# Sign work in four halves, weight sums behind the evacuations, and a contiguous copy of the keys

**Profile.** The page is one execution under the profiler, slowest core; times in us unless marked ns, Lnnn a source line. Parts: engine busy times, 40 slices in busy tenths (PEclk is TensorE's granted clock), DMA queues, the critical chain, the costliest instruction groups (busy, mean ns, idle before and its releaser), DMA issues.

```text
span 2863.5 us, 53148 instructions; the slowest of 8 cores (2842.4 to 2863.5 us)
## 1 busy us (share of the span) xinstructions
PE 2757.0 (96%) x16602; PEld 1551.7 (54%) x16602; DVE 1966.8 (69%) x3335; ACT 1361.2 (48%) x2285; POOL 515.4 (18%) x548
## 2 busy tenths in 40 slices
PE   5799999899899999999999999999999999999999
PEld 2466666556566667667666544444444444444444
DVE  3488888875566656567666477777777777666565
ACT  1556666564233233323333357777766555633331
POOL 1011111110000000000000245456454443100000
PEclk8999999999999999999999999999999999999999
DMA  9777777576766666466556613333321113645453
GB/s 229 144 182 180 184 184 181 136 158 176 254 190 185 188 200 192 140 177 203 173 165 182 249 56 100 97 118 96 100 87 40 49 52 89 166 127 130 130 133 92
DMA packets 433821, 423.41 MB, mean 148 GB/s; under 512 B 268932, under 2 KB 314116, under 8 KB 431752
## 3 DMA queue, kind: packets, MB, share of 16 engines
q1 hardware_dynamic: 423560, 394.84, 47.8%
q0 software_dynamic: 9984, 25.17, 5.5%
HBM read 303.77 MB, written 108.02 MB: 144 GB/s over the span
## 4 chain that ended last, share of the span: by engine, by line
PE 76%; DMA 8%; DVE 6%; issue 4%; ACT 3%; SPq 2%; DVEq 0%; POOL 0%; ACTq 0%; POOLq 0%
PE P L1332 14%; PE P L1339 14%; PE P L1128 12%; PE P L1224 11%; PE P L1281 11%; PE P L1158 5%; PE P L1110 3%; PE P L1169 2%; DMA prep<-dT 2%; DMA prep<-uT 2%; PE P L1070 2%; DMA Wq<-qT 1%; DMA wm<-wmod 1%; DMA gring<-wmod 1%; ACT Eb L2231 1%
## 5 line engine op out<-in xcount | busy, mean ns | idle before, releaser
L1224 PE MATMUL P<-PJ,hid 128*128 128x512 bf16 x2048 | 449.9, 379 | 1.3 <-ACT hid L2298 1.3
L2298 ACT ACTIVATE hid<-P,fcb_s 128x256 bf16<-128x256 f32 x512 | 214.8, 471 | 444.8 <-PE P L1128 444.8
L1339 PE MATMUL P<-D,Ap 128*128 128x512 fp8e4 x1792 | 387.0, 379 | 0.0
L1224 PEld LDWEIGHTS P<-PJ,hid 128*128 128x128 bf16 x2048 | 199.1, 98 | 234.7 <-issue 3.8
L1339 PEld LDWEIGHTS P<-D,Ap 128*128 128x128 f16 x1792 | 175.3, 98 | 211.6 <-issue 0.4
L874 POOL TENSOR_TENSOR va<-mv,epsc 128x1 f32<-128x1 f32 x96 | 29.3, 305 | 1361.1 <-DVE mv L1475 870.8
L1281 PE MATMUL P<-G,S 128*128 128x512 fp8e4 x1024 | 241.9, 379 | 5.8 <-DVE S L1880 5.8
L1128 PE MATMUL P<-xn2T,FCa 128*128 128x256 bf16 x2048 | 228.6, 274 | 8.4 <-DVE x2r L1797 7.9
L1332 PE MATMUL P<-Uw,XA 128*128 128x512 fp8e4 x1024 | 231.5, 379 | 0.0
L1332 PE MATMUL P<-Uw,XB 128*128 128x512 fp8e4 x1024 | 231.5, 379 | 0.0
L1128 PE MATMUL P<-xn2T,FCb 128*128 128x256 bf16 x2048 | 226.8, 273 | 0.0
(11 more groups left out here) (173 smaller groups left out, 4446.2 us busy)
## 6 DMA issues: line engine op xcount, KB each, us to landing
prep<-gT SPq DMA_DIRECT2D x128, 256.0 KB, 3.4
prep<-uT SPq DMA_DIRECT2D x128, 256.0 KB, 3.3
x1r<-scr_x SPq DMA_DIRECT2D x64, 512.0 KB, 4.2
xr<-x SPq DMA_DIRECT2D x32, 512.0 KB, 5.0
scr_x<-hb SPq DMA_DIRECT2D x32, 512.0 KB, 3.6
x2r<-scr_x SPq DMA_DIRECT2D x32, 512.0 KB, 6.3
xp<-x SPq DMA_DIRECT2D x32, 512.0 KB, 7.0
scr_x<-xp SPq DMA_DIRECT2D x32, 512.0 KB, 3.8
```

The source lines that it names most:

```text
L1224: mm = t.matmul(out=bank[:], lhsT=hid[:, (kc + 16) % 32, 128 * j:128 * (j + 1)], rhs=PJ[:, kc, 512 * n:512 * (n + 1)], start=(kc == first) ...
L1339: mm = t.matmul(out=bank[:], lhsT=lhs[:, m, :], rhs=rhs[:, m, :], start=(first and m == 0), stop=(m == 15), skip_group_check=not first)
L2298: a.activation(out=hid[:, (oc + 16) % 32, :], in_=bank[:, CX * b:CX * b + CX], func=AF.Gelu, bias=fcb[:, oc:oc + 1]).then_inc(gelu_out, 1)
```

**Starting point.**

- time, median of 3 runs: 3026.51 us (2859.54 to 3229.47)
- the profiled execution: 2865.07 us
- its span on the slowest core: 2863.5 us
- TensorE busy: 2757.0 us (96%)
- VectorE busy: 1966.8 us (69%)
- ScalarE busy: 1361.2 us (48%)
- GpSimd busy: 515.4 us (18%)
- TensorE's share of the chain that ended last: 76%

**Computes.**

```python
def _L0_attn_ref(x, ...):                       # H = 16 heads, head size 64
    xn = layer_norm(x, ln1_w, ln1_b)
    q = (xn @ q_w.T + q_b).reshape(B, N, H, D).transpose(0, 2, 1, 3)   # k, v likewise
    q = jax.nn.elu(q) + 1.0
    k = jax.nn.elu(k) + 1.0
    kv = jnp.einsum('bhnd,bhne->bnde', k, v)    # sums over the heads of one token
    qkv = jnp.einsum('bhnd,bnde->bhne', q, kv)
    k_sum = k.sum(axis=1)
    qk = jnp.einsum('bhnd,bnd->bhn', q, k_sum)
    x = x + (qkv / qk[..., None]).transpose(0, 2, 1, 3).reshape(B, N, C) @ o_w.T + o_b
    h = jax.nn.gelu(layer_norm(x, ln2_w, ln2_b) @ fc_w.T + fc_b, approximate=False)
    return x + (h @ proj_w.T + proj_b)

mod = (_silu(L0_c) @ L0_wmod).reshape(L0_c.shape[0], 6, 1, -1)
sa, ca, ga, sb, cb, gb = ...                    # the six rows of mod
ga = (2 * (ga >= 0) - 1) * jnp.maximum(jnp.abs(ga), 0.25)
gb = (2 * (gb >= 0) - 1) * jnp.maximum(jnp.abs(gb), 0.25)
x = x + ga * _L0_attn_ref(_layernorm(x) * (1 + ca) + sa, ...)
x = x + gb * _L0_ffn_ref(_layernorm(x) * (1 + cb) + sb, ...)
```

**Change tried.** The modulation rows are finished one chunk earlier (`CM` is `NX - 5`), and the sign rule runs as four pieces at four places of the chunk after it. In chunk 0 of pass two the weight sums stand behind all four evacuations. GpSimd copies the keys of chunks 0 to 13 so that the 128 columns of each group lie side by side, and the score products read that copy as weights. The wait of the keys' transfer is for that copy, and the wait for the score products of the chunk before stands at the queries' transfer.

```diff
+    Kc = at("Kc", 0, [128, 16, 128], BF16, extra=FB + 20480)
...
-    CM = NX - 4
+    CM = NX - 5
+    KCN = NX - 2
...
                 if c < NX:
                     s.wait_ge(kq_out, 8 * c + 4)
-                    if c > 0:
+                    if 0 < c <= KCN:
+                        s.wait_ge(kc_out, c)
+                    elif c > KCN:
                         s.wait_ge(at_SB, 4 * c)
                     head_split(Kd, Kst, kd_in)
...
                     s.wait_ge(kq_out, 8 * c + 8)
+                    if c > 0:
+                        s.wait_ge(at_SB, 4 * c)
                     head_split(Qd, Qst, qd_in)
...
+            def key_copy(c):
+                g.wait_ge(kd_in, 64 * (c + 1))
+                if c > 0:
+                    g.wait_ge(at_SB, 4 * c)
+                g.tensor_copy(out=Kc[:, :, :], in_=Kd[:, :].rearrange("p (n g) -> p g n", g=16)
+                              ).then_inc(kc_out, 1)
...
+                if 0 <= c < KCN:
+                    key_copy(c)
                 if c == NX - 2:
                     fca_piece(1)
+                    g.wait_ge(at_SB, 4 * KCN)
                     fca_piece(2)
...
                 if st == 0:
-                    t.wait_ge(kd_in, 64 * (c + 1))
+                    if c < KCN:
+                        t.wait_ge(kc_out, c + 1)
+                    else:
+                        t.wait_ge(kd_in, 64 * (c + 1))
                     t.wait_ge(qd_in, 64 * (c + 1))
...
                         mm = t.matmul(out=bank[:, 128 * gi:128 * (gi + 1)],
-                                      lhsT=Kd[64 * th:64 * th + 64, g::16],
+                                      lhsT=(Kc[64 * th:64 * th + 64, g, :] if c < KCN else
+                                            Kd[64 * th:64 * th + 64, g::16]),
                                       rhs=Qd[64 * th:64 * th + 64, g::16],
                                       start=True, stop=True)
...
+            def signed_half(n):
+                dst, hf = gacc[n // 2], n % 2
+                hs = slice(512 * hf, 512 * (hf + 1))
+                if n == 0:
+                    v.wait_ge(mod_ev, 4)
+                else:
+                    v.wait_ge(mod_fix, 4 * n)
...
                 v_evac(c, 0)
+                if c == CM + 1:
+                    signed_half(0)
                 elu(c, 1)
...
+                if c == CM + 1:
+                    signed_half(1)
                 elu(c, 3)
...
+                if c == CM + 1:
+                    signed_half(2)
                 for q in gsteps.get(c, ()):
                     ga_step(q)
...
+                if c == CM + 1:
+                    signed_half(3)
...
-                    v.wait_ge(mod_ev, 4)
-                    signed(gacc[0], 0)
-                    signed(gacc[1], 8)
...
                     pj_evac(c, u)
-                    for q in parts[2 + u]:
-                        bg_step(q)
+                    if c > 0:
+                        for q in parts[2 + u]:
+                            bg_step(q)
...
+                if c == 0:
+                    for part in parts:
+                        for q in part:
+                            bg_step(q)
```

More of the change, by code:

```diff
@@ L238, in build_nc @@
     kq_mm = sem("kq_mm"); kq_act = sem("kq_act"); kq_out = sem("kq_out")
+    kc_out = sem("kc_out")
     kd_in = sem("kd_in"); qd_in = sem("qd_in")
@@ L568, in _ @@
                         128 * kc:128 * (kc + 1), c0:c0 + 512]).then_inc(gx_in[q % 4], 16)
-                if c == CM + 1:
+                if c == CM + 2:
                     for m in range(2):
@@ L1593, in ga_step @@
                                            op1=ALU.add).then_inc(gx_step, 1)
[L1595 to L1611, removed]
+            def signed_half(n):
[5 more added lines that the diff above has]
+                    v.wait_ge(mod_fix, 4 * n)
+                v.scalar_tensor_tensor(out=gsc[0][:], in0=dst[:, hs], scalar=-1.0,
+                                       in1=dst[:, hs], op0=ALU.mult, op1=ALU.max
+                                       ).then_inc(mod_fix, 1)
+                v.tensor_scalar(out=gsc[1][:], in0=dst[:, hs], scalar1=0.0, scalar2=2.0,
+                                op0=ALU.is_ge, op1=ALU.mult).then_inc(mod_fix, 1)
+                v.wait_ge(mod_fix, 4 * n + 2)
+                v.tensor_scalar(out=gsc[0][:], in0=gsc[0][:], scalar1=0.25, scalar2=None,
+                                op0=ALU.max).then_inc(mod_fix, 1)
+                v.wait_ge(mod_fix, 4 * n + 3)
+                v.scalar_tensor_tensor(out=dst[:, hs], in0=gsc[1][:], scalar=-1.0,
+                                       in1=gsc[0][:], op0=ALU.add, op1=ALU.mult
+                                       ).then_inc(mod_fix, 1)
             for c in range(NX):
```

**Effect.** Change in run time: +0.89%.

The changed kernel is slower by 0.9%: the ratio to the kernel before is 1.0089, with a 95% interval from 1.0059 to 1.012. Its median over 7 runs is 2895.43 us (2879.15 to 3248.49) beside 2945.67 us (2857.87 to 3229.47) of the kernel before. The profiled execution took 2879.15 us (2865.07 us before).

The account below looks back on a forecast made before the run. TensorE was taken to set the pace in pass one, busy 35.71 of a chunk's 36 us. The terms 3 + 4 + 7 - 1 = 13 us took 2865 us to 2852 us, range 2832 to 2878 us.

Parts of the forecast that it names:

- GpSimd's copy of the keys: Once a chunk, 2048 elements per partition: it may hold up VectorE now and then; 1 us taken off the gain.
- the strongest way to a slower kernel: Each of 14 copies blocks VectorE about 8 us against 5.6 to spare; TensorE loses 34 us against 14 gained: 2885 us.
- The score products: Pass one: contiguous keys save an estimated 0.05 us of each group's exposed first weight load, 56 groups, 3 us.
- The sums behind the evacuations: Pass two's first chunk: moving the sums behind the evacuations removes TensorE's 7.38 us stall, counted as 7 us.
- The sign rule: End of a chunk in pass one: spreading sign work that costs TensorE 6.07 us once saves an estimated 4 us.

**Why the prediction was wrong.**

I forecast 2852 us, 13 us less than the profiled execution of the kernel before. The measured ratio of 1.0089 is about 25 us more (2865 times 0.0089), outside the range. It was a sum of four terms.

**The main cause, and the step that failed: GpSimd's copy of the keys holds VectorE up.** I took off 1 us for it. It cost some 22 us (2865 times the 0.0078 between the changed kernel's ratio and 1.0011, that of the kernel with the copy left out); the copy added to the kernel before cost 18 us (2865 times 0.0064), the gain of the score products taken off. Each of the 14 copies takes 3.9 us, and a VectorE operation with two inputs in SBUF that starts during one ends only after it, in all 109 cases of the two kernels with the copy: the last query operation of a chunk took up to 4.4 us instead of 0.69 us. On the two slowest cores of the changed kernel the stretched operations lost 20.2 and 21.0 us in all, on the others 3.3 to 7.5 us, and the time from the first score product to pass two was 585.2 and 577.6 us there. With the copy left out that time was at most 567.0 us and the kernel ran at 1.0011 (0.9998 to 1.0025) of the kernel before; with the copy alone added to the kernel before it was up to 595.4 us and the ratio 1.0064 (1.002 to 1.0108). With two fills in place of the copy, nearly as long but reading nothing, it was at most 567.4 us, and the query operation took 0.69 us in the midst of a fill.

The prediction named this as the strongest way to a slower kernel, with 8 us of blocking for each of 14 copies against 5.6 us of spare VectorE time, and 2885 us. It was wrong to compare the block with VectorE's spare time per chunk. A block of 3 us never filled that time, but it sits at the end of a chunk, ahead of the quotient and of the queries' transfer, and behind these comes the transfer that the next chunk's output projection needs, with some 6 us from issue to use (297.57 to 303.69). In one such place TensorE waited 1.51 us, and the next 16 products held it for 5.13 us instead of 3.46 us, at a granted clock of 0.78 and 0.65. That is 3.2 us lost for an operation 2.9 us longer (3.62 instead of 0.69 us). On core 7 the trace shows five such waits, of 1.34 to 2.08 us, that it does not have without the copy. So less blocking than I had priced was enough. And the mean of the cores is not the metric: it rose by 4 us in pass one (565.5 to 569.6), the slowest core by 12 us (573.3 to 585.2).

**The score products, forecast 3 us: the size held, in TensorE's own time.** Eight products take 1.02 us instead of 1.08 us at the same place, 0.06 us in 56 such steps, 3.4 us. I had put the gain down to the first weight load of each step. That is not shown: the median load got 0.03 us shorter (0.146 to 0.113 us), half of the gain. With contiguous weights the load unit still idles 0.45 us at the end of a step, so the loads alone do not set its pace, and the strided queries as what does is inferred from that; no run took the queries' stride away. In the time from the first score product to pass two the gain can't be told from scatter: 562.4 us with the fills, which use contiguous weights, beside 562.7 us without the copy.

**The sums behind the evacuations, forecast 7 us: this step failed too.** The stall of 2.4 to 7.4 us went, and one of 6.3 to 9.5 us came at the transposes of chunk 2, some 35 us after the place of the old one. With this part alone pass two, from its first fc product to its last projection product, took 950.3 us in the mean of the cores, 944.3 us before. I treated the wait as belonging to the evacuation. It belongs to VectorE's fixed list, in which 14 sums of the first chunk and 7 of the next, paced by their loads, stand between the first evacuations and the next norm's biases. Asking for the tiles earlier left 6.8 to 10.8 us of stall; with the biases ahead of the sums as well the stall fell to 1.92 us at most, and waits of up to 6.8 us for the evacuations of chunk 1 took its place (pass two 954.5 us). Neither of these two orders made the kernel faster than the one before. What fewer sums in these two chunks would bring wasn't tried. The 7 us also came from one core: on the others the old stall was 2.4 to 6.4 us.

**The sign rule, forecast 4 us: about right.** It was never run alone. In the three kernels with the sign rule spread, the sums moved and neither copy nor fill, the time from the first score product to pass two was 562.1 to 563.0 us in the mean of the cores; with the sums moved alone 567.6 us, in the kernel before 565.5 us. That is 3 to 5 us, with scatter of about 2 us. The waits agree: the one of 6.07 us in the kernel before, behind which eight products took 3.57 us instead of 1.90 us, is gone without the copy, and three of 1.46, 1.29 and 0.75 us stand in its place: 2.6 us less of waiting and 1.7 us less for the products, some 4 us. In the changed kernel a copy fell on one of the four pieces on the slowest core; the piece took 4.03 us instead of 0.68 us, and TensorE waited 4.08 us behind it instead of 0.75 us.

**What to carry to other kernels.**

Before work is given to GpSimd because it is idle, look at what VectorE does in the same microseconds and what stands behind that in its list: an operation with two SBUF inputs waits out a GpSimd read, and its delay counts by the place, not by VectorE's spare time. With eight cores and a metric of the slowest, price an event that depends on phase at its worst core. When a stall is caused by work in an in-order list, moving that work further down moves the stall; trace the list to the next thing that TensorE needs before counting the stall as a gain.

**What the runs showed of the hardware that was not expected.**

A single-input VectorE operation can be held up too, and a GpSimd instruction that only writes is enough. The sign rule's TENSOR_SCALAR on 512 f32 columns takes 0.43 us otherwise. VectorE's timeline on core 0 of the changed kernel, during a copy that ran from 547.88 for 3.92 us:

```profile
548.15 3.93 DVE L1629 TENSOR_SCALAR gsc<-gsc 128x512 f32<-128x512 f32 x1
```

And on core 0 of the kernel with two fills in the copy's place, GpSimd and VectorE:

```profile
550.38 1.80 POOL L914 MEMSET Kc<- 128x2048 bf16 x1 [12.32 <-DMA Kd<-Kst]
550.70 1.76 DVE L1627 TENSOR_SCALAR gsc<-gacc 128x512 f32<-128x512 f32 x1
...
552.30 1.90 POOL L916 MEMSET Kc<- 128x2048 bf16 x1
552.57 1.92 DVE L1630 TENSOR_SCALAR gsc<-gsc 128x512 f32<-128x512 f32 x1
```

The copy can be held up in turn, as on core 3 of the changed kernel: a TENSOR_SCALAR that started with the copy took its usual 0.42 us, and the copy took 4.18 us instead of 3.9 us.

```profile
552.63 4.18 POOL L914 COPY Kc<-Kd 128x2048 bf16<-128x2048 bf16 x1 [12.64 <-DMA Kd<-Kst]
552.64 0.42 DVE L1626 TENSOR_SCALAR gsc<-gacc 128x512 f32<-128x512 f32 x1
```

The fills left the query operation, with its two inputs in SBUF, alone (0.69 us). The Trainium skill, "SBUF — State Buffer", section "Who interferes with whom", says that VectorE in a two-port mode, which `tensor_scalar` can enter, takes the pair of ports that it shares with GpSimd, and that the later of the two blocks fully; the 3.93 us behind the copy and the 1.76 and 1.92 us behind fills of 1.80 and 1.90 us agree. A copy also leaves operations that read one input from PSUM at about their usual length: on core 7 of the changed kernel one ran from 520.99 for 3.90 us, and the quotient in it took 1.07 us and the projection's evacuation 0.68 us.
